# Eleven of 806 gathered tiles per attention pass moved from GpSimd's queue to SyncE's, through two side buffers

## The diff under test

In each of the two attention passes SyncE gathers tiles 91, 155, 219, ..., 731 (`SIDE_ATT`, 11 of them, 64 apart, each the last tile of its quad: quads 22, 38, ..., 182). It issues the 128 row DMAs of one tile over 16 quads, 8 behind each load of `turned_all`, into one of two halves of `bn` (called `beside` here). With every second group of 8 it loads 16 indices into registers. When the 16 quads are over it waits for the rows (`beside_in`) and for `agg`, and copies the half into the tile's ring slot (`beside_out`). VectorE waits for that copy before it scores the quad. GpSimd leaves these tiles out. The indices are put into `side_rows` again, ahead of the gat table's stores.

```diff
+SIDE_FROM, SIDE_STEPS = 5, 16
+SIDE_ROWS = P // SIDE_STEPS
+SIDE_ATT = tuple(QUAD * (SIDE_FROM + SIDE_STEPS * (i + 1) + 1) + QUAD - 1 for i in range(11))
...
+        beside = bn[:, :, :].rearrange("p (s a) f -> p s (a f)", s=2)
...
-            def load_turned(n):
+            def load_turned(n, table, ring):
...
                 for q in range(NQ_FULL):
                     if q >= OHT:
                         sp.wait_ge(got, at_got[n] + q - OHT + 1)
                     sp.dma_start(oht_ring[q % OHT], turned_all[q]).then_inc(msg_in[q % OHT], 16)
+                    if q == SIDE_FROM:
+                        for i in range(TABS):
+                            sp.wait_ge(tab_out[i], 16 * tab_at[m][i])
+                    i, k = divmod(q - SIDE_FROM, SIDE_STEPS)
+                    if 0 <= i < len(SIDE_ATT):
+                        if k == 0 and i >= 2:
+                            sp.wait_ge(beside_out[i % 2], 16 * (at[i % 2] + i // 2))
+                        if k % 2 == 0:
+                            _, rows = nc.values_load_multi_w_load_instructions(
+                                side_rows[i:i + 1, SIDE_ROWS * k:SIDE_ROWS * (k + 2)], engines=[ENG.SP], min_val=0,
...
+                        for j in range(SIDE_ROWS):
+                            row = SIDE_ROWS * k + j
+                            sp.dma_start(beside[row:row + 1, i % 2, 0:width],
+                                         table[bass.ds(rows[SIDE_ROWS * (k % 2) + j], 1), :]).then_inc(beside_in[i % 2], 16)
+                    if 0 <= i - 1 < len(SIDE_ATT) and k == 0:
+                        t = SIDE_ATT[i - 1]
+                        sp.wait_ge(beside_in[(i - 1) % 2], 16 * P * (at[(i - 1) % 2] + (i - 1) // 2 + 1))
+                        if t // QUAD >= QUADS:
+                            sp.wait_ge(agg, at_agg[n] + QUAD * (t // QUAD + 1) - SPAN)
+                        sp.dma_start(ring[:, t % SPAN, :], beside[:, (i - 1) % 2, 0:width])\
+                            .then_inc(beside_out[(i - 1) % 2], 16)
...
+            side_indices(idx_a, SIDE_ATT, 1)
...
                     for t in range(QUAD * q, min(QUAD * (q + 1), T_REAL)):
-                        nc.gpsimd.indirect_dma_start(
+                        if t not in SIDE_ATT:
+                            nc.gpsimd.indirect_dma_start(
...
                         dve.wait_ge(quad_in[q % QUADS], landed(at_in[ph], q))
+                        for j, t in enumerate(SIDE_ATT):
+                            if t // QUAD == q:
+                                dve.wait_ge(beside_out[j % 2], 16 * (at_beside[ph][j % 2] + j // 2 + 1))
```

More of the change, by code:

```diff
@@ L423, in gnn @@
         side_in = [sem(f"side_in{i}") for i in range(4)]
+        beside_in = [sem(f"beside_in{i}") for i in range(2)]
+        beside_out = [sem(f"beside_out{i}") for i in range(2)]
         block = ctx.enter_context(nc.Block())
@@ L442, in landed @@
             k = q % QUADS
[L443 to L447, removed]
+            rows = [[min(QUAD, T_REAL - QUAD * r) - sum(t // QUAD == r for t in beside_tiles)
+                     for r in range(k, NQ_FULL, QUADS)] for beside_tiles in (SIDE, SIDE_ATT, SIDE_ATT)]
+            return 16 * (sum(sum(r) for r in rows[:n]) + sum(rows[n][:q // QUADS + 1]))
         at_in = {"1": 0, "2": 1, "3": 2}
+        at_beside = {"2": (0, 0), "3": tuple(len(range(k, len(SIDE_ATT), 2)) for k in range(2))}
         at_chunk = {"2": 0, "3": BODIES}
@@ L580, in _, with side_indices @@
             msgs_p = msgs.rearrange("(p t) w -> p (t w)", t=TM)
-            def load_turned(n):
+            def side_indices(idx, tiles, n):
+                k = len(tiles)
+                with nc.allow_non_contiguous_dma("one index of each partition, for the rows of a tile"):
+                    sp.dma_start(side_all[0:k, :].rearrange("i p -> p i"), idx[:, tiles[0]:tiles[-1] + 1:tiles[1] - tiles[0]])\
+                        .then_inc(side_idx, 16)
+                sp.wait_ge(side_idx, 32 * n + 16)
+                sp.dma_start(side_rows[0:k, :], side_all[0:k, :]).then_inc(side_idx, 16)
+                sp.wait_ge(side_idx, 32 * n + 32)
+            def load_turned(n, table, ring):
+                at = at_beside[n]
+                m = int(n)
+                width = ring.shape[2]
+                rows = ()
                 for q in range(NQ_FULL):
@@ L586, in load_turned @@
                     sp.dma_start(oht_ring[q % OHT], turned_all[q]).then_inc(msg_in[q % OHT], 16)
+                    if q == SIDE_FROM:
[8 more added lines that the diff above has]
+                                side_rows[i:i + 1, SIDE_ROWS * k:SIDE_ROWS * (k + 2)], engines=[ENG.SP], min_val=0,
+                                max_val=NB * P - 1,
+                                skip_runtime_bounds_check_because="the indices point to rows of the table")
+                        for j in range(SIDE_ROWS):
[9 more added lines that the diff above has]
+                            .then_inc(beside_out[(i - 1) % 2], 16)
             def load_half(first, h):
@@ L613, in _ @@
                 load_half(h * HALF, h % RING)
[L615 to L620, removed]
+            side_indices(idx_b, SIDE, 0)
             for b in range(NB):
@@ L644, in _ @@
                     .then_inc(tab_out[i], 16)
-            load_turned("2")
+            load_turned("2", gat_table, gat_ring)
             b0 = 0
@@ L652, in _ @@
                 b0 += k
-            load_turned("3")
+            load_turned("3", kv_table, kv_ring)
             half = nodes_part(1).start
@@ L775, in _ @@
                     for t in range(QUAD * q, min(QUAD * (q + 1), T_REAL)):
-                        nc.gpsimd.indirect_dma_start(
-                            ring[:, t % SPAN, :], None, table,
-                            bass.IndirectOffsetOnAxis(ap=idx_a[:, t:t + 1], axis=0)).then_inc(quad_in[q % QUADS], 16)
+                        if t not in SIDE_ATT:
+                            nc.gpsimd.indirect_dma_start(
+                                ring[:, t % SPAN, :], None, table,
+                                bass.IndirectOffsetOnAxis(ap=idx_a[:, t:t + 1], axis=0)).then_inc(quad_in[q % QUADS], 16)
         @block.scalar
```

## The program it belongs to

```python
# layer 2: attention from two per-node scores
x_src = x[src].reshape(-1, h, d)
...
alpha = jnp.einsum('ehd,hd->eh', x_src, a_src) + jnp.einsum('ehd,hd->eh', x_dst, a_dst)
alpha = jnp.where(alpha >= 0, alpha, 0.2 * alpha)
...
weighted = x_src * alpha[..., None]
out = jax.ops.segment_sum(weighted, dst, num_segments=n)
# layer 3: attention from query and key products
scores = jnp.sum(Q_t * K_s, axis=-1) * scale
scores = scores + (edge_features @ We + be)
...
weighted_V = probs[:, :, None] * V_s
aggregated = jax.ops.segment_sum(weighted_V.reshape(n_edges, -1), targets, num_segments=n_nodes)
return aggregated @ Wo + bo
```

## The kernel as it stood

| | us |
|---|---|
| median of 3 runs | 4634.09 |
| lowest and highest run | 4626.75 and 4639.99 |
| the profiled execution, its own time | 4627.09 |
| span of its instructions | 4625.4 |
| share of the span: TensorE busy | 64% |
| VectorE, ScalarE, GpSimd busy | 46%, 32%, 69% |

### One profiled run, no edit

How to read it: one execution, slowest core, us unless ns; L and a number is a source line. 1 busy time by engine, 2 the same in 40 slices (tenths; PEclk the granted TensorE clock), 3 DMA queues, 4 the chain that set the end, 5 groups by cost and what they waited for, 6 DMA issues and landing times. The chain is left out here.

```text
span 4625.4 us, 62956 instructions
## 1 busy us (share of the span) xinstructions
PE 2950.9 (64%) x16123; PEld 2546.0 (55%) x16123; DVE 2127.7 (46%) x5357; ACT 1501.9 (32%) x3920; POOL 3204.5 (69%) x3287
## 2 busy tenths in 40 slices
PE   6765555545745444343436888888985777777777
PEld 5664455435743333333335767777774655666665
DVE  8853333324543001000004555555556777777777
ACT  3231111100004433333334444444443344444442
POOL 1667777777823777777776777777772777777773
PEclk7587767767877555555556666666667788888888
DMA  3563333337733111111113344444432555555553
GB/s 100 189 173 121 134 134 123 133 116 267 283 125 138 54 53 51 54 54 54 54 54 108 109 109 107 109 108 108 109 106 83 157 157 158 157 156 159 157 155 91
DMA packets 263281, 562.93 MB, mean 122 GB/s; under 512 B 70741, under 2 KB 84579, under 8 KB 262006
## 3 DMA queue, kind: packets, MB, share of 16 engines
q0 software_dynamic: 119152, 279.48, 21.8%
q1 hardware_dynamic: 133708, 266.25, 17.0%
q10 hardware_dynamic: 10090, 13.23, 1.0%
HBM read 410.29 MB, written 149.98 MB: 121 GB/s over the span
## 5 line engine op out<-in xcount | busy, mean ns | idle before, releaser
L762 POOL DMA_INDIRECT work<-rel_table,idx_b x793 | 757.5, 955 | 376.7 <-issue 372.2
L746 POOL DMA_INDIRECT msgs<-work,idx_a x806 | 813.5, 1009 | 281.5 <-issue 242.7
L776 POOL DMA_INDIRECT work<-kv_table,idx_a x806 | 769.1, 954 | 282.7 <-issue 242.2
L776 POOL DMA_INDIRECT work<-gat_table,idx_a x806 | 769.7, 955 | 263.6 <-issue 263.0
L1349 PE MATMUL banks<-work,arena 128*128 128x128 f32 x1616 | 384.8, 418 | 597.5 <-DMA work<-rel_table,idx_b 449.1
L1349 PEld LDWEIGHTS banks<-work,arena 128*128 128x128 f32 x1616 | 337.5, 312 | 650.7 <-issue 650.7
L852 ACT ACTIVATE arena<-iota,dst_local 128x128 f32<-128x128 f32 x1616 | 513.8, 389 | 512.4 <-PE banks L1098 512.2
L1111 PE MATMUL banks<-work,arena 128*128 128x136 f32 x3232 | 650.4, 363 | 39.3 <-DVE work L1509 28.7
L1111 PEld LDWEIGHTS banks<-work,arena 128*128 128x128 f32 x3232 | 585.7, 262 | 108.0 <-issue 90.8
L977 ACT ACTIVATE arena<-iota,dst_local 128x128 f32<-128x128 f32 x808 | 257.1, 389 | 541.4 <-PE banks L1349 541.4
L1098 PE MATMUL banks<-nil 128*128 128x272 bf16 x1616 | 419.6, 352 | 0.0
(11 more groups left out here) (327 smaller groups left out, 4669.1 us busy)
## 6 DMA issues: line engine op xcount, KB each, us to landing
work<-msgs SPq DMA_DIRECT2D x105, 516.0 KB, 5.8
attr<-turned_all SPq DMA_DIRECT2D x204, 256.0 KB
turned_all<-work SPq DMA_DIRECT2D x202, 256.0 KB, 3.6
w_rel<-turned_all SPq DMA_DIRECT2D x200, 256.0 KB, 2.7
work<-rel_table SPq DMA_DIRECT2D x1664, 0.5 KB
msgs<-work,idx_a POOLq DMA_INDIRECT x806, 2.4
work<-gat_table,idx_a POOLq DMA_INDIRECT x806, 2.5
work<-kv_table,idx_a POOLq DMA_INDIRECT x806, 2.9
```

What stands on the lines that cost most here:

```text
L746: nc.gpsimd.indirect_dma_start(msgs_all, bass.IndirectOffsetOnAxis(ap=idx_a[:, t:t + 1], axis=0), msg_ring[:, t % SPAN, :], None).then_inc ...
L762: nc.gpsimd.indirect_dma_start(row_ring[:, t % SPAN, :], None, rel_table, bass.IndirectOffsetOnAxis(ap=idx_b[:, t:t + 1], axis=0)).then_in ...
L776: nc.gpsimd.indirect_dma_start(ring[:, t % SPAN, :], None, table, bass.IndirectOffsetOnAxis(ap=idx_a[:, t:t + 1], axis=0)).then_inc(quad_i ...
```

## A guess before measuring

GpSimd's gathers, 1.26 us each, were taken to bound both attention passes. 22 fewer save 27.7 us, SyncE's work, its waits and the rest cost 0: 4634.09 - 27.7 = 4606.4 us, range 4597 to 4622 us.

## Timing with the edit

Change in run time: -0.64%.

The changed kernel runs in 4603.22 us (median of 4 runs, 4598.26 to 4607.42) against 4631.95 us before (4 runs, 4626.75 to 4639.99). The medians differ by 28.7 us. The ratio over the runs is 0.9936, with a 95% interval of 0.9920 to 0.9953 (that of the two medians is 0.9938). The forecast was 27.7 us less, 4606.4 us.

A forecast was written before the change was run, and what follows sets the result against it.

The forecast's parts named there:

- The bound: Both attention passes: GpSimd sets the pace, 1.26 us for each gather, 5.04 us for a quad.
- The term of 27.7 us: Both attention passes: 22 gathers x 1.259 us less on GpSimd's path, the whole forecast gain.
- Part 1: GpSimd leaves out 11 tiles in each attention pass: 13.8 us less for each, 27.7 us in all.
- Part 2: SyncE's added work for one quad, both passes: 4.2 to 4.8 us, taken as 4.5, below 5.04 us.
- Part 3: SyncE's waits for the sums at loads 21, 37, ..., 181: about 7 us standing still, 8 us slack, cost 0.
- The formula with its slack of 8 us: Growth of an attention pass if SyncE falls behind: 176 x (c - 5.04) - 8 us.
- Part 4: Attention passes: index copies and table wait hidden, row DMAs do not slow GpSimd's gathers; value 0, 1.6 us either way.
- Rival 1: Both attention passes: SyncE becomes the bound if c exceeds 5.04 us; gain gone at 5.16, 4682 us at 5.3; chance 0.09.
- c: SyncE's work for one quad in an attention pass: 4.2 to 4.8 us, taken as 4.5.
- Rivals 2 and 3: TensorE takes over in gat, 4620 us, chance 0.07; rows hold up gathers or loads in DMA engines, 4634 us, 0.06.
- the list of signs: Attention passes: 795 gathers at 1.26 us, about 1000 us each; SyncE's fetch waits 100 to 200 us in gat.

The follow-up runs named there:

- the two overloaded kernels: Against the full change's side tile every 16 quads: one every 12, 4851.72 us; one every 13 with 32 indices to a load, 4663.69 us.

## Review

### Why the prediction was right, point by point

**The bound.** GpSimd's pace was the bound and still is. The change of time followed the number of gathers: by the ratios 22 fewer gave 30 and 27 us, with nothing in their place 28.7 us (0.0062 x 4625), 11 fewer 13 us. The term of 27.7 us was the right size. That the forecast time lies only 3.2 us from the measured one is in part luck, since single runs scatter by 9 us; 2.1 of the 3.2 us are the median of before, which a fourth run moved.

**Part 1, per pass.** The sum was right, its halves were a little off: by the profiles 16.1 us in gat and 9.1 in kv, where 13.8 was forecast for each; the deviations partly cancel. The costliest groups of the page show it, first of before, then of after (busy us, mean ns of one, idle before):

```profile
L776 POOL DMA_INDIRECT work<-kv_table,idx_a x806 | 769.1, 954 | 282.7 <-issue 242.2
L776 POOL DMA_INDIRECT work<-gat_table,idx_a x806 | 769.7, 955 | 263.6 <-issue 263.0
```

```profile
L818 POOL DMA_INDIRECT work<-kv_table,idx_a x795 | 763.2, 960 | 279.6 <-issue 277.7
L818 POOL DMA_INDIRECT work<-gat_table,idx_a x795 | 756.9, 952 | 260.7 <-issue 260.3
```

In gat the mean gather fell from 955 to 952 ns, in kv it rose from 954 to 960 ns. 795 x 0.003 = 2.4 us and 795 x 0.006 = 4.8 us are the two deviations. The gathers themselves are drawn out now and then: the medians stay at 944 to 947 ns in all kernels. With nothing in the gathers' place gat was 998.6 us too, so gat's bonus needs no rows of SyncE. It is no more than the scatter of gat's long gathers: their sum over 0.945 us is 6.2 to 8.0 us in the profiles without rows in gat and 4.2 to 8.9 in those with them.

**Part 2, SyncE's quad.** 4.41 us against the 4.5 taken. It held although the only rows for it came from another pass, without 256 KB loads on the same queue: with them, eight rows still take 3.10 us, which is 7 x 0.41 + 0.23, and an index load adds 1.2 us (4.93 against 3.69 us for a quad), where 1.3 was read.

**Part 3, the wait for the sums.** 7.3 us on average against 7, SyncE catches up within the next 15 quads, and TensorE did not wait for a load in mid-pass, nor VectorE for a copy, in the changed kernel. The formula with its slack of 8 us gave growths of 136 and 38 us for the two overloaded kernels, where 129 and 35 us were measured; that bears out the growth for each quad, but is too coarse to measure the 8 us.

**Part 4.** "Value 0, 1.6 us either way" for the rows' effect on GpSimd was right for gat and too narrow for kv (2 to 5 us). The relation pass, from which it was read, moves 512 bytes a row at a DMA share of 0.20, and kv 1024 bytes at 0.53; which of these differences matters was not shown. The cost is small enough that the timed kernel with the rows alone shows none.

**Rival 1** did not come true, but it is the design's real limit, and nearer than the prediction had it. There the limit stood as 5.04 us. It is GpSimd's own pace, which falls with each gather taken away: 4.96 us with 11 tiles (795 x 1.259 / 202), 4.94 with 13, 4.93 with 15. SyncE's 4.41 us is 89% of it. The prediction took the gathers off ("and loses 13.8") but held c against the old 5.04; with 4.96 in its formula the gain is gone at c = 5.08 us, not at 5.16. **Rivals 2 and 3** did not show: VectorE still waited for gathers in 188 of 202 quads of gat, and the loss of the whole gain would have needed 1.4% on each gather, where kv lost 0.5%. The Trainium skill, "DMA: Bandwidth & Descriptors", section "Issuing engines are not separate DMA queues", says that starting DMAs from several engines saves only the time that the sequencer takes to start them, usually little beside the DMA itself. The first half is what was measured: the rows added alone changed nothing that can be timed, the issues taken away gave the whole gain. The second half is not so in this kernel, where the 1.26 us from one gather to the next on GpSimd's queue are the bound of both passes at a DMA share of 0.41 to 0.53.

**What the list of signs had.** All came out but one. SyncE's wait for fetches was to be 100 to 200 us in gat and was 111.2 us; the passes were to be about 1000 us and were 998.0 and 1004.3. The exception is "all gathers at 1.26 us": 1.265 in kv.

### What to carry to other kernels

When one queue's issue is the bound, count what it issues and give some of it to a queue that waits, in portions so small that its own duty is never late: the gain is the number of items times their pace. The helper's time for one period has to be held against the period after the change, not the one before, and the margin is a cliff: at 89% and 97% of the period the change gave 0.6%, at 105% it cost 0.8%, at 116% it cost 5%. A wait in the helper's queue cost nothing here, since what stands behind it was prefetched far enough, and that could be worked out from the rows of the engine that it waits for.

### What the runs showed of the hardware

- A row DMA with an index from a register costs SyncE 0.41 us with its register work (0.224 to 0.228 us of it the DMA instruction), alike for rows of 512, 544 and 1024 bytes: eight rows take 3.10 us in gat and in kv.
- Loading indices from SBUF into registers stopped SyncE for 1.3 us for 16 and 2.2 us for 32 of them.
- GpSimd's indirect gathers of 128 rows stand 1.25 us apart at the median whether a row has 544 or 1024 bytes; only their mean moves, between 951 and 960 ns for the gather itself (944 to 947 ns at the median, and 305 ns more to the next one).
- 2816 row DMAs of SyncE beside 1612 gathers of GpSimd changed the time by a ratio of 0.9997 (0.9988 to 1.0007).
